# Another order of work in the slots of six attention layers, on four engines

**Trace summary.** How to read it: one execution, slowest core, us unless ns; L and a number is a source line. 1 busy time by engine, 2 the same in 40 slices (tenths; PEclk the granted TensorE clock), 3 DMA queues, 4 the chain that set the end, 5 groups by cost and what they waited for, 6 DMA issues and landing times.

```text
span 1883.0 us, 85178 instructions
## 1 busy us (share of the span) xinstructions
PE 1731.8 (92%) x33584; PEld 1370.8 (73%) x33584; DVE 1608.4 (85%) x3868; ACT 1388.1 (74%) x3701; POOL 1333.5 (71%) x1226
## 2 busy tenths in 40 slices
PE   5999789998899998899998999998999999999997
PEld 3555477777778877777886787877778777777876
DVE  6788789998589997699996799995899995899985
ACT  4788667886678776678875677785788775778865
POOL 4455578887388886578885688884788883888872
PEclk9899799999999999999999999999999999999999
DMA  5000111111211111211111211110211110211111
GB/s 132 6 6 4 44 39 42 34 34 36 63 42 34 45 34 25 74 43 34 34 42 29 69 40 42 34 35 24 81 36 34 45 35 24 76 41 34 34 36 49
DMA packets 59088, 77.47 MB, mean 41 GB/s; under 512 B 16608, under 2 KB 31674, under 8 KB 57914
## 3 DMA queue, kind: packets, MB, share of 16 engines
q1 hardware_dynamic: 58938, 75.36, 15.2%
HBM read 22.63 MB, written 1.05 MB: 13 GB/s over the span
## 4 chain that ended last, share of the span: by engine, by line
PE 56%; DVE 12%; POOL 11%; issue 10%; ACT 9%; SPq 1%; POOLq 0%; DMA 0%; DVEq 0%; ACTq 0%
PE y_ps L524 9%; PE s_ps L476 8%; PE proj_ps L455 7%; PE tr_ps L465 6%; POOL qk L1518 6%; PE proj_ps L457 5%; PE pv_ps L506 4%; PE proj_ps L456 4%; ACT square L818 4%; DVE by_cos L1091 3%; PE s_ps L698 3%; DVE by_sin L1091 3%; DVE sumsq L1103 3%; PE y_ps L516 2%; POOL p_sb L1535 2%
## 5 line engine op out<-in xcount | busy, mean ns | idle before, releaser
L1511 POOL TENSOR_TENSOR qk<-by_cos,by_sin 128x512 f32<-128x512 f32 x388 | 498.5, 1285 | 198.8 <-DVE by_sin L1091 198.0
L1518 POOL TENSOR_TENSOR qk<-qk,inv_norm 128x512 f32<-128x512 f32 x388 | 405.2, 1046 | 83.5 <-ACT inv_norm L824 68.5
L818 ACT ACTIVATE square<-proj_ps 128x512 f32<-128x512 f32 x364 | 217.6, 598 | 110.3 <-PE proj_ps L457 93.0
L455 PE MATMUL proj_ps<-w_hi,x_hi 128*128 128x512 f32 x546 | 269.2, 493 | 22.4 <-DVE by_sin L1091 19.7
L1091 DVE TENSOR_TENSOR by_cos<-proj_ps,tab 128x512 f32<-128x512 f32 x364 | 249.6, 686 | 35.3 <-ACT square L818 33.3
L465 PE MATMUL tr_ps<-ident,qk 128*128 128x128 f32 x1544 | 238.6, 277 | 40.7 <-POOL qk L1518 25.6
L1103 DVE TENSOR_REDUCE sumsq<-square 128x8 f32<-128x512 f32 x388 | 262.0, 675 | 0.0
L465 PEld LDWEIGHTS tr_ps<-ident,qk 128*128 128x128 f32 x1544 | 181.3, 142 | 110.6 <-POOL qk L1518 78.0
L1091 DVE TENSOR_TENSOR by_sin<-proj_ps,tab 128x512 f32<-128x512 f32 x364 | 247.3, 679 | 0.0
L1524 POOL TENSOR_TENSOR s_sb<-s_sb,row_max 128x512 f32<-128x512 f32 x192 | 205.2, 1069 | 31.9 <-DVE row_max L1122 31.0
L457 PE MATMUL proj_ps<-w_hi,x_lo 128*128 128x512 f32 x546 | 218.0, 399 | 0.0
(11 more groups left out here) (173 smaller groups left out, 4101.6 us busy)
## 6 DMA issues: line engine op xcount, KB each, us to landing
arena<-v SPq DMA_DIRECT2D x388, 130.0 KB, 2.4
w_raw<-in_L_ffn_Wqkv SPq DMA_DIRECT2D x7, 1536.0 KB, 6.6
wo<-in_L_ffn_Wo SPq DMA_DIRECT2D x7, 512.0 KB, 3.9
w_raw<-in_L_ffn_W SPq DMA_DIRECT2D x7, 341.0 KB, 6.0
c_in<-in_ctx SPq DMA_DIRECT2D x16, 64.0 KB, 1.8
xn<-in_fside_BxS SPq DMA_DIRECT2D x1, 1024.0 KB, 5.9
out<-z SPq DMA_DIRECT2D x4, 256.0 KB, 3.1
w<-in_L_ffn_W SPq DMA_DIRECT2D x12, 64.0 KB
```

The costliest lines, as they stand in the source:

```text
L455: pe.matmul(ps[:], x_hi[:], w_hi[:, col], start=True, stop=False)
L818: act.activation(square[:, c % 2, :], ps[QK_AT[c] % 2][:], ACT.Square).then_inc(squared, 1)
L1511: pool.tensor_tensor(heads(qk[:, c, :]), heads(by_cos[:, c % 2, :]), heads(by_sin[:, c % 2, :])[:, :, ::-1, :], ALU.add).then_inc(qk_added, 1)
L1518: pool.tensor_tensor(ap, ap, inv_norm[:, c, :].unsqueeze(2).to_broadcast([128, 8, DH]), ALU.mult).then_inc(qk_ready, 1)
```

**Timings so far.**

| what | before |
|---|---|
| median of 3 runs | 1885.37 us (1882.39 to 1887.41) |
| the profiled execution, its own time | 1884.77 us |
| its span | 1883.0 us |
| TensorE matmul busy | 1731.8 us (92%) |
| VectorE busy | 1608.4 us (85%) |
| ScalarE busy | 1388.1 us (74%) |
| GpSimd busy | 1333.5 us (71%) |
| chain that ended last | PE 56%, DVE 12%, POOL 11%, issue 10%, ACT 9% |

**Computes.**

```python
def attn_layer(x, Wqkv, qs, ksc, Wo):
    qkv = x @ Wqkv
    q, k, v = jnp.split(qkv, 3, -1)
    ...
    q = l2norm(q) * qs
    k = l2norm(k) * ksc
    ...
    q = q * cos * scale + rotate_half(q) * sin * scale
    k = k * cos * inv + rotate_half(k) * sin * inv
    out = local_attention(q, k, v)
    ...
    return out @ Wo
for i in range(DEPTH):
    x = attn_layer(shift_tokens(x), Wqkv[i], q_scale[i], k_scale[i], Wo[i]) + x
    x = ffn_layer(shift_tokens(x), ln_g[i], ln_b[i], W1[i], b1[i], W2[i], b2[i]) + x
```

**Change tried.** In `slot`, the same calls are made on TensorE, ScalarE and VectorE, in another order; on GpSimd only the steps of a layer's last slot change places. No operation, size or semaphore is changed.

```diff
--- before.py
+++ after.py
@@ -704,36 +704,35 @@
                     if first:
                         pe.wait_ge(z_ready, L * NF + (NB - NF))
                     scores(T, par, 0)
+                    if first:
+                        qk_transpose(T, 2)
                     if front_on:
                         project(T + 1, 0)
                     if behind >= 1:
                         p_transpose(T - 1, 1)
                     if front_on:
                         project(T + 1, 1)
-                    if first:
-                        qk_transpose(T, 2)
-                    qk_transpose(T, 3)
                     if behind >= 2:
                         shift_state(T - 2, tile_of(z, n - 2, D // 2))
+                    qk_transpose(T, 3)
                     if behind >= 1:
                         values(T - 1, 1 - par, 1)
-                    if front_on:
-                        project(T + 1, 2)
+                    if not front_on:
+                        f_transpose(0, tr_ps)
+                    scores(T, par, 1)
                     if behind >= 1:
                         att_transpose(T - 1, 0)
-                    scores(T, par, 1)
-                    if not front_on:
-                        f_transpose(0, tr_ps)
-                    if front_on:
+                    if front_on:
+                        project(T + 1, 2)
                         project(T + 1, 3)
                         qk_transpose(T + 1, 0)
+                    p_transpose(T, 0)
                     if behind >= 1:
                         att_transpose(T - 1, 1)
-                    p_transpose(T, 0)
                     if front_on:
                         project(T + 1, 4)
+                        project(T + 1, 5)
                         qk_transpose(T + 1, 1)
-                        project(T + 1, 5)
                     values(T, par, 0)
                     if front_on and not last_front:
                         x_transpose(T + 2)
@@ -976,45 +975,43 @@
                                    bias=param[0:m, 5 + c:6 + c]).then_inc(gelu_done, 1)
 
                 def slot(T, n, par, first=False, behind=2, front_on=True, last_front=False):
+                    if first:
+                        qk_out(T, par, 2)
                     if not first:
                         norms(T, 3)
                     if front_on:
                         square_chunk(T + 1, 0)
                     if behind >= 1:
                         p_out(T - 1, 1)
+                    qk_out(T, par, 3)
                     if front_on:
                         square_chunk(T + 1, 1)
-                    if first:
-                        qk_out(T, par, 2)
-                    qk_out(T, par, 3)
+                    exps(T, 0)
                     if front_on:
                         norms(T + 1, 0)
+                    if not front_on:
+                        f_out(0, tr_ps)
                     if behind >= 1:
                         att_out(T - 1, 0)
                     if front_on:
                         v_out(T + 1, 1 - par, 0)
-                    exps(T, 0)
-                    if not front_on:
-                        f_out(0, tr_ps)
-                    if front_on:
                         square_chunk(T + 1, 2)
                         norms(T + 1, 1)
                         qk_out(T + 1, 1 - par, 0)
+                    p_out(T, 0)
                     if behind >= 1:
                         att_out(T - 1, 1)
                     if behind >= 2:
                         ln_std(T - 2, par)
-                    p_out(T, 0)
                     if front_on:
                         qk_out(T + 1, 1 - par, 1)
+                        norms(T + 1, 2)
                         square_chunk(T + 1, 3)
-                        norms(T + 1, 2)
                     if front_on and not last_front:
                         x_out(T + 2)
+                    exps(T, 1)
                     if front_on:
                         v_out(T + 1, 1 - par, 1)
-                    exps(T, 1)
-                    if front_on:
                         qk_out(T + 1, 1 - par, 2)
 
                 layer_slots(act.Fori, L, slot)
@@ -1364,7 +1361,6 @@
 
                 def slot(T, n, par, first=False, behind=2, front_on=True, last_front=False):
                     if first:
-
                         dve.wait_ge(ld_w1, L * 16)
                         dve.tensor_copy(w1_hi[:], w1_raw[:]).then_inc(w1_hi_done, 1)
                         dve.tensor_scalar(param[:], params[:, bass.ds(L - 1, 1), :].rearrange("p a b -> p (a b)"), 1.0, None,
@@ -1373,12 +1369,13 @@
                         add_out(T - 2, n - 2)
                     mask(T, 0)
                     row_maxima(T, 0)
+                    if front_on:
+                        times_cos(T + 1, 0, L - 1)
+                        sum_squares(T + 1, 0)
                     if not front_on:
                         dve.wait_ge(ld_w, L * 16 + 16)
                         w_round(0, L + 1)
                     if front_on:
-                        times_cos(T + 1, 0, L - 1)
-                        sum_squares(T + 1, 0)
                         times_sin(T + 1, 0, L - 1)
                         clamp_norm(T + 1, 0)
                     if behind >= 2:
@@ -1386,41 +1383,43 @@
                     if front_on:
                         times_cos(T + 1, 1, L - 1)
                         times_sin(T + 1, 1, L - 1)
-                        sum_squares(T + 1, 1)
                     if behind >= 1:
                         sums_inverse(T - 1, 1)
                     if behind >= 2:
                         dve.wait_ge(stat_done, T - 1)
+                    if front_on:
+                        sum_squares(T + 1, 1)
+                    if behind >= 2:
+                        ln_variance(T - 2, par)
                     if behind >= 1:
                         normalise(T - 1, 1)
-                    if behind >= 2:
-                        ln_variance(T - 2, par)
-                    if front_on:
-                        clamp_norm(T + 1, 1)
-                    mask(T, 1)
                     if not front_on:
                         w_round(1, L + 1)
                     if front_on:
+                        clamp_norm(T + 1, 1)
+                    if front_on and not last_front:
+                        stage(T + 2, n + 2, L * 4 + 12)
+                    if front_on:
                         times_cos(T + 1, 2, L - 1)
                         times_sin(T + 1, 2, L - 1)
+                    mask(T, 1)
+                    if front_on:
+                        sum_squares(T + 1, 2)
                     row_maxima(T, 1)
-                    if not front_on:
-                        w_round(2, L + 1)
-                    if front_on:
-                        sum_squares(T + 1, 2)
-                    if front_on and not last_front:
-                        stage(T + 2, n + 2, L * 4 + 12)
                     if front_on:
                         clamp_norm(T + 1, 2)
                     if behind >= 2:
                         ln_apply(T - 2, n - 2, par)
+                    sums_inverse(T, 0)
                     if front_on:
                         times_cos(T + 1, 3, L - 1)
+                        times_sin(T + 1, 3, L - 1)
                         sum_squares(T + 1, 3)
-                        times_sin(T + 1, 3, L - 1)
+                    normalise(T, 0)
+                    if not front_on:
+                        w_round(2, L + 1)
+                    if front_on:
                         clamp_norm(T + 1, 3)
-                    sums_inverse(T, 0)
-                    normalise(T, 0)
 
                 layer_slots(dve.Fori, L, slot)
 
@@ -1599,17 +1598,19 @@
                     if not first:
                         scale_rotated(T, 3)
                     center(T, 0)
+                    if front_on:
+                        add_rotated(T + 1, 0)
                     if not front_on:
                         w_rest(0, L * 3 + 1)
                     if front_on:
-                        add_rotated(T + 1, 0)
                         scale_rotated(T + 1, 0)
                         add_rotated(T + 1, 1)
+                    if not front_on:
+                        w_rest(1, L * 3 + 2)
+                    if front_on:
                         scale_rotated(T + 1, 1)
                         add_rotated(T + 1, 2)
                     center(T, 1)
-                    if not front_on:
-                        w_rest(1, L * 3 + 2)
                     if front_on:
                         scale_rotated(T + 1, 2)
                     if front_on and not last_front:
```

More of the change, by code:

```diff
@@ L712, in slot @@
                         project(T + 1, 1)
-                    if first:
-                        qk_transpose(T, 2)
-                    qk_transpose(T, 3)
                     if behind >= 2:
                         shift_state(T - 2, tile_of(z, n - 2, D // 2))
+                    qk_transpose(T, 3)
```

(26 more changed lines are left out.)

**After the run.** The edit hardly moved the run time (-0.43%).

| | before | after |
|---|---|---|
| median, 8 runs each | 1884.19 us (1882.39 to 1887.49) | 1877.37 us (1872.31 to 1882.15) |
| ratio | | 0.9957, 95% interval 0.9945 to 0.9969 |
| span of the profiled execution | 1883.0 us | 1880.4 us |
| slot in the loop, mean | 14.39 us | 14.31 us |

The kernel is faster by 0.43% by the ratio of the runs; the medians lie 6.8 us apart (0.36%), where 32 us were forecast. The profiled execution of after was the slowest of its eight (1882.15 us). The slot is the mean distance between the first masks in VectorE's timeline, from the fifth to the fifteenth slot of each layer (60 distances).

The account below looks back on a forecast made before the run. VectorE's 13.88 us a slot was taken as floor; slots of 14.0 to 14.1 us instead of 14.39 gain about 0.33 us, times 96 slots 32 us: 1853 us, 8 times in 10 between 1830 and 1882.

Parts of the forecast that it names:

- the ring: In a layer's slot: a cycle through all engines, from first scores to the next, said to keep the slot above 13.88 us.
- VectorE's need as a floor of 13.88 us: In each layer slot: VectorE's busy time, 13.88 of 14.39 us, bounds any order; at most 0.5 us a slot gained.
- The ring through the first sine and the third projection: TensorE stands still until the first sine ends; second scores and a transposition put ahead of the third projection fill that time.
- The third square ready when VectorE asks for its cosine: Fourth projection directly behind the third, so its square should be ready for VectorE's cosine; little slack; no size given.
- The wait of 0.19 us ahead of the first cosine: VectorE's wait ahead of the first cosine, 0.19 us, should shrink as the next scores start earlier.
- The strongest way to a slower kernel, the clamp behind the normalisation: Last clamp behind the normalisation delays a transposition and ScalarE's second square; at 0.25 us a slot, 1909 us; slower: chance 0.12.
- The ends of the layers as neutral: At the layers' ends little is moved, so no gain or loss was counted there.

**Why the prediction was right in direction and wrong in size.**

**Main cause.** The new order takes away the standstill of TensorE behind the first sine, but puts VectorE's copy of the next state under a running GpSimd addition. The copy then waits for the end of that addition: its median rose from 0.42 to 0.86 us, in the ring that sets the slot. TensorE now waits for the third sine, which stands behind the copy (0.19 us a slot in the mean of 60), where it had waited for the first (0.24 us). With the order of after kept and the copy alone written as a reduction, which isn't held, the copy took 0.28 us, TensorE's wait for VectorE was gone, and the kernel took 1847.16 us instead of 1877.37: about 30 us (26 us by the ratios to the kernel before, which was measured beside each: 0.9817 and 0.9957). With the order of before and that same copy it took 1883.19 us, as before. So the order alone is worth 36 us, some 5 us either way by the interval of the ratio, and the hold takes 26 to 30 us of them back: 6.8 us were gained where 32 were forecast.

**VectorE's need as a floor of 13.88 us: the step that failed.** The forecast read VectorE's 43.40 busy of 45 us as work that no order can change, followed the new order with those durations, and so got 13.9 us for VectorE and a slot of 14.0 to 14.1 us; the slot measured 14.31 us. The durations weren't fixed. The copy was 0.42 us long before since it waited 0.2 us for GpSimd; the same instruction takes 0.22 us when GpSimd is idle. The first half of the layer norm was 1.00 us long, and 0.27 us where it isn't held. In the new order the copy grew to 0.86 us, VectorE's busy time grew to 14.10 us a slot, and with the copy as a reduction the whole slot was 13.94 us, with VectorE busy for 43.86 of 45 us in the same stretch, or 13.59 us. A busy sum with holds in it is neither a floor nor a constant. The Trainium skill (SBUF — State Buffer, Who interferes with whom) states that VectorE and GpSimd share one port pair under an exclusive lock, that a `tensor_scalar` copy may need that pair and that `tensor_reduce` on trn2 never contends. The traces agree: 0.86 us and 0.28 us for the two forms at the same place, and 0.81 us for a copy of an eighth of the columns.

**The ring through the first sine and the third projection: right, but not the whole of it.** The forecast held that TensorE stands still until the first sine ends, as the third projection starts only then, that all behind it is late, and that the second scores, put ahead of that projection, would fill the time. Before, TensorE waited for the end of that sine (at 1448.73 us in one slot), 0.24 us a slot in the mean. After, the third projection has left the chain. With the hold out of the way the slot fell by 0.45 us (14.39 to 13.94), more than the 0.33 us forecast, and the time by 36 us where 32 were forecast. That these lie so close is in part luck. The forecast had VectorE as the limit, at 13.9 us, and 13.7 us for TensorE; without the hold VectorE was busy for 13.59 us and the chain ran through TensorE for whole slots, at 13.94 us. A second wait of TensorE, 0.20 us for GpSimd's scaling ahead of a transposition, which the forecast didn't name, went as well. And the forecast took its gain for all 96 slots, while 36 us at 0.45 us a slot are what 80 slots give.

**The third square ready when VectorE asks for its cosine: so in after, but by luck.** The forecast held that the fourth projection, put directly behind the third, comes early enough for its square to be ready. VectorE didn't wait ahead of that cosine in after, where the held copy stands right ahead of it. With the copy as a reduction at the same place it waited 0.12 us there, and with the copy moved ahead of the first mask 0.31 us. In those two runs VectorE no longer set the slot.

**The wait of 0.19 us ahead of the first cosine: wrong.** VectorE waits there for the first square, and the wait was to shrink as the next scores start earlier. It stands at 0.19 us after as well, and also with the copy as a reduction: the first mask and the first square both follow from the same first scores, so an earlier start moves both. In all three (before, after, and after with the reduction) the mask started 0.13 us behind the end of the scores. With the copy moved ahead of the mask it started 0.31 us behind them, and only there, of these four, did the wait fall, to 0.03 us.

**The strongest way to a slower kernel, the clamp behind the normalisation: did not happen.** The forecast feared that the last clamp (the lower bound on a sum of squares), now behind the normalisation, would delay a transposition and so the second square on ScalarE. ScalarE did wait for that transposition (it was idle for 0.58 us ahead of copying its result), but in the same slot of after the second square ended at 1449.10 us, and the second cosine started at 1449.35, directly behind the layer norm's statistics of 1449.20. VectorE didn't wait for it. A slower kernel was near on another way: with the copy moved back to its old place within the new order, both halves of the layer norm met GpSimd instructions (1.07 and 1.08 us), and the kernel took 1900.41 us. So the new place of the copy, held as it is there, was still worth 23 us within the new order.

**The ends of the layers as neutral: about right in sum, for two reasons that cancel.** From the first mask of a layer's last slot to that of the next layer 57.2 to 58.1 us passed before and 56.3 to 57.6 us after, some 1.2 us less for each of five layers. Against it the first four slots of the six layers took 8.2 us more in all (343.2 us before, 351.4 after). Most of TensorE's standstills that nothing in the profile releases lie there, and these rose from 2.7 to 12.7 us. They came with every run of the new order, also with the two fastest (11.9 us with the copy ahead of the first mask, 11.4 us with it as a reduction), so they aren't the main cause of the small gain. Where they come from, and what the gain would be without them, stays open.

**What to carry to other kernels.**

Where VectorE and GpSimd run side by side, an instruction's length in the profile can be mostly a wait for the other engine: compare an operation's minimum with its median before taking busy time as work. When an order of work is changed, check for each VectorE instruction that can be held what GpSimd does at its new time, and put it where GpSimd itself waits, or write it in a form that isn't held. A new order that fills an engine makes such a hold count: here a copy longer by 0.58 us lengthened the slot by 0.37 us, while in the old order shortening the copy by 0.15 us gained nothing.

**What the runs showed of the hardware.**

- A VectorE `TENSOR_SCALAR` copy in SBUF started under a GpSimd `TENSOR_TENSOR` ended 0.08 to 0.09 us behind the latter, in 85 of 85 cases in each of the traces of before and after, and the `SCALAR_TENSOR_TENSOR` of 128x64 grew from 0.27 to 1.07 us in the same way. A `TENSOR_REDUCE` of the same 128x128 stayed within 0.270 to 0.288 us in all 98 cases of either run with it, 85 of them started under a GpSimd instruction.
- One hold can pass to a neighbour: in the old order, freeing the copy moved the layer norm's hold from its first half (1.00 us) to its second (1.07 us), and the slot stayed at 14.39 us.
- TensorE stood still in the middle of a block of scores, in the kernel after for up to 1.95 us, with nothing that the profile shows it waiting for, mostly near the start or the end of a layer. In the chain of after:

```profile
1345.56 0.72 PE s_ps L476 x42
1346.28 1.95 issue
1348.23 0.34 PE s_ps L476 x13
```

The gaps of this kind of over 0.1 us, ahead of any matmul, sum to 11.1 to 15.3 us in the six traces of the new order and to 2.0 and 2.7 us in the two of the old one.
